# Scatters of empty tiles to pad rows of their own, with a wait count from a table

## The diff under test

Each empty tile scatters to a block of 128 pad rows of its own; the output tensor has seven more such blocks, cleared during the attention. There is a semaphore per scatter buffer (three) instead of one. A table holds for every tile the count to wait for on the scatter just ahead: zero for an empty tile. Every tile still waits for the scatter two before it. The count of waits passed (`adds_landed`) and the copy of the row numbers move ahead of the wait for the tile's result, and `y_final(t)` waits for one more of that count.

```diff
-PAD_ROWS = P
+USED_TILES = N_ASSIGN // P
+PAD_ROWS = P * (1 + N_SLOT_TILE - USED_TILES)
...
-        POOL_DMA_SEMS = ["xg0", "xg1", "xg2", "added"]
+        POOL_DMA_SEMS = ["xg0", "xg1", "xg2", "added0", "added1", "added2"]
...
+            def clear_pads():
+                pads = out_t[N_TILE + 1:N_TILE + PAD_ROWS // P, :, :].rearrange("t p d -> p t d")
+                sp.dma_start(pads, zero_rows[:, 0:D].unsqueeze(1).broadcast_to([P, PAD_ROWS // P - 1, D]))\
+                    .then_inc(L["zero_out"], 16)
...
+                if (i, s) == (1, 0):
+                    clear_pads()
...
-            sp.wait_ge(L["added"], N_SLOT_TILE * 16)
+            for n in range(UNROLL):
+                sp.wait_ge(L[f"added{n}"], N_SLOT_TILE // UNROLL * 16)
...
+            count(add_pad[:, 0:USED_TILES], [[0, USED_TILES]], 0, 0)
+            count(add_pad[:, USED_TILES:N_SLOT_TILE], [[P, N_SLOT_TILE - USED_TILES]], P, 0)
+            count(add_pad[:, N_SLOT_TILE:], [[0, SLOT_COLS - N_SLOT_TILE]], 0, 0)
+            count(add_turn[:, :, :], [[16, (N_SLOT_TILE + 5) // UNROLL], [0, UNROLL]], 0, 0)
...
-            def add(t, n):
-
-
+            def add(t, n, turn):
+
+
+                earlier_adds = pool.value_load(tile_tab[0:1, 5, bass.ds(t, 1)], min_val=0,
+                                               max_val=N_SLOT_TILE // UNROLL * 16)
+                pool.wait_ge(L[f"added{(n + UNROLL - 1) % UNROLL}"], earlier_adds)
+                pool.wait_ge(L[f"added{(n + 1) % UNROLL}"], (turn + n // 2) * 16)
+                pool.nop().then_inc(S["adds_landed"], 1)
+                pool.tensor_copy(add_row[n][:, :], slot_add[:, bass.ds(t, 1)]).then_inc(S["pool_link"], 1)
+                pool.wait_ge(S["pool_link"], times(t + 21))
                 pool.wait_ge(S["y_done"], times(t + 1))
-                pool.nop().then_inc(S["adds_landed"], 1)
-                pool.tensor_copy(add_row[n][:, :], slot_tok[:, bass.ds(t, 1)]).then_inc(S["pool_link"], 1)
-                pool.wait_ge(S["pool_link"], times(t + 17))
                 pool.nop().then_inc(S["pool_waited"], 1)
                 pool.indirect_dma_start(out, bass.IndirectOffsetOnAxis(add_row[n][:, :], 0), y_out[n][:, :], None,
                                         bounds_check=N_TOK + PAD_ROWS - 1, compute_op=ALU.add)\
-                    .then_inc(L["added"], 16)
+                    .then_inc(L[f"added{n}"], 16)
...
+            pool.wait_ge(S["adds_known"], times(1))
             with pool.Fori(0, N_SLOT_TILE // UNROLL) as i:
...
-                    pool.wait_ge(L["added"], i * (UNROLL * 16) + 16 * n)
-                    add(t, n)
+                    add(t, n, i)
...
+            link(dve.tensor_copy(tab_f[:, 4, :], tab_f[:, 1, :]))
...
-                dve.wait_ge(S["adds_landed"], times(t - 1))
+                dve.wait_ge(S["adds_landed"], times(t))
...
+            link(dve.scalar_tensor_tensor(out=pad_add[:, :], in0=pad_row[:, :], scalar=0.0,
+                                          in1=add_pad[:, :], op0=ALU.is_gt, op1=ALU.mult))
+            link(dve.tensor_tensor(slot_add[:, :], slot_tok[:, :], pad_add[:, :], ALU.add))
+            turns_used = add_turn[:, :, :].rearrange("p a n -> p (a n)")[:, 2:2 + SLOT_COLS]
+            link(dve.tensor_tensor(tile_tab[:, 5, :], turns_used, tab_f[:, 4, :], ALU.mult))
+            dve.nop().then_inc(S["adds_known"], 1)
             with dve.Fori(0, N_SLOT_TILE // UNROLL) as i:
```

More of the change, by code:

```diff
@@ L92, in attention_and_experts @@
         slot_gate = sb("slot_gate", [P, SLOT_COLS], F32)
-        tile_tab = sb("tile_tab", [P, 5, SLOT_COLS], I32)
+        tile_tab = sb("tile_tab", [P, 6, SLOT_COLS], I32)
+        slot_add = sb("slot_add", [P, SLOT_COLS], I32)
+        add_pad = sb("add_pad", [P, SLOT_COLS], F32)
+        add_turn = sb("add_turn", [P, (N_SLOT_TILE + 5) // UNROLL, UNROLL], F32)
         raw = [sb(f"raw{m}", [P, 2 * F_DIM], F32) for m in range(3)]
@@ L171, in attention_and_experts @@
         pad_row = table("pad_row", SLOT_COLS)
-        tab_f = table("tab_f", 4, SLOT_COLS)
+        tab_f = table("tab_f", 5, SLOT_COLS)
+        pad_add = table("pad_add", SLOT_COLS)
         assert place["at"] <= nc.sbuf_usable_end
@@ L208, in attention_and_experts @@
                     "first_gates_done", "til_hot_done",
-                    "slots_read", "tables_done",
+                    "slots_read", "tables_done", "adds_known",
                     "xT_lo_done", "hidden_done", "hT_lo_done", "y_done", "ln1_link", "ln2_link", "gate_taken",
@@ L373, in _ @@
                 sp.wait_ge(L[n], landed(N_TILE // 2))
-            sp.wait_ge(L["zero_out"], landed(2))
-            sp.wait_ge(L["added"], N_SLOT_TILE * 16)
+            sp.wait_ge(L["zero_out"], landed(3))
+            for n in range(UNROLL):
+                sp.wait_ge(L[f"added{n}"], N_SLOT_TILE // UNROLL * 16)
         @block.gpsimd
@@ L422, in _ @@
             count(part_id[:, :], [[1, 1]], N_TOK + 1, 1)
+            count(add_pad[:, 0:USED_TILES], [[0, USED_TILES]], 0, 0)
+            count(add_pad[:, USED_TILES:N_SLOT_TILE], [[P, N_SLOT_TILE - USED_TILES]], P, 0)
+            count(add_pad[:, N_SLOT_TILE:], [[0, SLOT_COLS - N_SLOT_TILE]], 0, 0)
+            count(add_turn[:, :, :], [[16, (N_SLOT_TILE + 5) // UNROLL], [0, UNROLL]], 0, 0)
             pool.memset(before[:, :], 0.0).then_inc(S["pool_link"], 1)
             pool.memset(ones[:, :], 1.0).then_inc(S["pool_link"], 1)
-            pool.wait_ge(S["pool_link"], times(15))
+            pool.wait_ge(S["pool_link"], times(19))
             pool.affine_select(out=before[:, :], in_=before[:, :], compare_op=ALU.is_gt, fill=-1.0, base=0,
                                pattern=[[1, P]], channel_multiplier=-1).then_inc(S["pool_link"], 1)
-            pool.wait_ge(S["pool_link"], times(16))
+            pool.wait_ge(S["pool_link"], times(20))
             pool.nop().then_inc(S["consts_done"], 1)
@@ L551, in _ @@
                 pool.wait_ge(L[f"x2_out{n}"], landed(N_TILE // 2))
-            pool.wait_ge(L["zero_out"], landed(2))
+            pool.wait_ge(L["zero_out"], landed(3))
             pool.wait_ge(L["gates_out"], landed(1))
@@ L560, in gather @@
                 pool.nop().then_inc(S["pool_waited"], 1)
-                pool.indirect_dma_start(xg[n][:, :], None, xn_rows, bass.IndirectOffsetOnAxis(gather_row[n][:, :], 0),
-                                        bounds_check=N_TOK + PAD_ROWS - 1).then_inc(L[f"xg{n}"], 16)
-            def add(t, n):
+                pool.indirect_dma_start(xg[n][:, :], None, xn_rows[0:N_TOK + P, :], bass.IndirectOffsetOnAxis(gather_row[n][:, :], 0),
+                                        bounds_check=N_TOK + P - 1).then_inc(L[f"xg{n}"], 16)
+            def add(t, n, turn):
[6 more added lines that the diff above has]
+                pool.wait_ge(S["pool_link"], times(t + 21))
                 pool.wait_ge(S["y_done"], times(t + 1))
-                pool.nop().then_inc(S["adds_landed"], 1)
-                pool.tensor_copy(add_row[n][:, :], slot_tok[:, bass.ds(t, 1)]).then_inc(S["pool_link"], 1)
-                pool.wait_ge(S["pool_link"], times(t + 17))
                 pool.nop().then_inc(S["pool_waited"], 1)
```

## The program it belongs to

```python
# x: (8, 256, 256); ctx: (8, 256, 256); 16 heads of 16; window 64
x = x + attention(layernorm(x), ctx, ctx, W_proj, b_proj)     # masked where |i - j| > 64
xf = layernorm(x).reshape(2048, 256)
top_v, top_i = top_k(xf @ Wg, 2)                              # Wg: (256, 8)
top_w = softmax(top_v)
h1 = einsum('nd,edf->enf', xf, W1); h3 = einsum('nd,edf->enf', xf, W3)   # f = 1024
y = einsum('enf,efd->end', silu(h1) * h3, W2)
out = x + sum over the two chosen experts of top_w * y
```

## Baseline

| | |
|---|---|
| time, median of 3 runs (lowest to highest) | 605.19 us (604.4 to 605.95) |
| profiled execution | 605.57 us, span 603.9 us |
| TensorE matmul busy | 523.6 us (87%) |
| GpSimd busy | 305.4 us (51%) |
| scatter: 39 issues, issue to landing | median 3.9 us |
| gather: 39 issues, issue to landing | median 2.9 us |
| TensorE busy, 250 to 568 us | 316.91 of 318 us |
| TensorE busy, 576 to 604 us | 10.18 of 28 us |

### Profiler output for the unedited kernel

One profiled execution on the slowest core, in us unless ns is written; L12 is line 12 of the kernel. 1 busy time (PEld: TensorE's weight loads), 2 busy tenths in 40 slices (PEclk: granted clock), 3 DMA queues, 4 the chain that ended last, 5 costly groups with the idle time before them and its releaser, 6 DMA issues.

```text
span 603.9 us, 16307 instructions
## 1 busy us (share of the span) xinstructions
PE 523.6 (87%) x3930; PEld 434.5 (72%) x3931; DVE 333.3 (55%) x1149; ACT 333.1 (55%) x881; POOL 305.4 (51%) x331
## 2 busy tenths in 40 slices
PE   3888888887887258999999999999999999999970
PEld 2666666766765156888888888888888888888860
DVE  4588988888886782433535453343533434333360
ACT  2799998998995006245564733634624633343440
POOL 6546666666651134534567665555653563332322
PEclk9999999999999568999999999999999999999995
DMA  7633233233111341621627263163442122212111
GB/s 214 207 88 86 74 89 93 77 93 94 46 36 41 80 165 48 204 32 18 224 38 235 35 227 53 40 204 44 148 105 35 18 35 35 35 18 35 26 17 18
DMA packets 39115, 51.48 MB, mean 85 GB/s; under 512 B 5568, under 2 KB 33728, under 8 KB 39072
## 3 DMA queue, kind: packets, MB, share of 16 engines
q1 hardware_dynamic: 31584, 40.59, 22.0%
q0 software_dynamic: 7488, 10.39, 10.3%
HBM read 41.32 MB, written 9.64 MB: 84 GB/s over the span
## 4 chain that ended last, share of the span: by engine, by line
PE 59%; DVE 4%; issue 2%; DMA 1%; POOLq 0%; DVEq 0%; ACT 0%; POOL 0%; ACTq 0%
PE ps L1254 34%; PE ps L1268 11%; PE ps L1270 6%; PE ps L1312 5%; PE ps L1231 1%; DMA out_dram<-y_out,add_row 1%; DVE row_hot L955 1%; PE ps L1147 0%; POOLq L48 0%; DVE til_hot L949 0%; DVE upto L925 0%; DVEq L990 0%; DVE row_f L953 0%; PE ps L1133 0%; ACT y_small L690 0%
## 5 line engine op out<-in xcount | busy, mean ns | idle before, releaser
L1254 PE MATMUL ps<-wts,xT 128*128 x896 | 215.5, 396 | 3.2 <-DVE xT L995 2.2
L1254 PEld LDWEIGHTS ps<-wts,xT 128*128 128x128 f32 x896 | 166.6, 189 | 37.2 <-issue 4.1
L629 ACT ACTIVATE probs<-masked,neg_max 128x192 f32<-128x192 f32 x256 | 112.8, 446 | 6.0 <-DVE neg_max L780 6.0
L1268 PE MATMUL ps<-wts,hT 128*128 x298 | 109.9, 408 | 4.3 <-DVE hT L1039 4.3
L1024 DVE TENSOR_TENSOR hidden<-ps,gated 128x512 f32<-128x512 f32 x78 | 53.1, 690 | 104.7 <-PE ps L1254 63.2
L1270 PE MATMUL ps<-wts,hT 128*128 x298 | 83.9, 282 | 0.0
L524 POOL TENSOR_TENSOR wts<-raw,wts 128x2048 f32 x14 | 64.5, 4606 | 35.0 <-DVE wts L1011 18.5
L572 POOL DMA_INDIRECT out_dram<-y_out,add_row x39 | 62.5, 1602 | 36.1 <-POOL add_row L569 36.1
L780 DVE CUSTOM_DVE_ANT_0 masked<-ps,mask 128x192 f32<-128x192 f32 x256 | 75.9, 352 | 7.1 <-PE ps L1079 4.3
L714 ACT ACTIVATE gated<-ps 128x512 f32<-128x512 f32 x78 | 45.9, 597 | 54.3 <-PE ps L1254 53.3
L1268 PEld LDWEIGHTS ps<-wts,hT 128*128 128x128 f32 x298 | 56.1, 188 | 16.7 <-issue 5.2
(11 more groups left out here) (153 smaller groups left out, 759.9 us busy)
## 6 DMA issues: line engine op xcount, KB each, us to landing
raw<-in_L_ffn_W_dram SPq DMA_DIRECT2D x24, 1024.0 KB, 5.4
v_in<-in_ctx_dram SPq DMA_DIRECT2D x16, 256.0 KB, 4.3
x_in<-in_x_dram SPq DMA_DIRECT2D x16, 128.0 KB, 2.1
k_in<-in_ctx_dram SPq DMA_DIRECT2D x16, 128.0 KB, 2.2
x_res<-in_x_dram SPq DMA_DIRECT2D x16, 128.0 KB, 2.8
out_dram<-x SPq DMA_DIRECT2D x16, 128.0 KB, 1.7
xn_rows_dram<-xn SPq DMA_DIRECT2D x16, 128.0 KB, 1.7
xg<-xn_rows_dram,gather_row POOLq DMA_INDIRECT x39, 2.9
```

The costliest lines, as they stand in the source:

```text
L629: ins = act.activation(probs[g][:, a // 2, :, a % 2, :], masked[g][:, a, :].rearrange("p (j c) -> p j c", j=3), ACT.Exp, scale=-1.0, bias= ...
L1254: ins = pe.matmul(ps_h[:, m, a, :], xT[n][:, x_part, c, :], w[:, part, c, HALF * a:HALF * a + HALF], start=first or not whole, stop=last)
L1268: pe.matmul(ps_out[:, :], hT[n][:, 0, c, :], w[:, c, :, :].rearrange("p a n -> p (a n)"), start=(c == cs[0]), stop=False)
```

## A guess before measuring

The prediction took TensorE to bound the loop over slot tiles and the last two empty tiles' chained scatters to bound the end. It summed 605.19 - 3.1 + 0.3 = 602.4 us, range 601.1 to 604.5.

## On the chip

The kernel needs nearly the same time, 0.44% less.

| | before | after |
|---|---|---|
| time, median of 7 runs each (lowest to highest) | 605.68 us (604.4 to 607.66) | 602.77 us (600.22 to 604.64) |
| profiled execution, its span | 605.57 us, 603.9 us | 604.64 us, 603.0 us |
| end of the last result to the last scatter's issue | 591.52 to 595.63: 4.11 us | 593.82 to 594.70: 0.88 us |
| scatter, issue to landing, median | 3.9 us | 3.8 us |

After over before is 0.9956, with a 95% interval of 0.9937 to 0.9975: 2.9 us faster. The profiled execution after is the longest of its seven, so its times of day at the end may be compared with those of before only as distances.

What follows compares the result with a forecast made beforehand.

Steps and rivals of the forecast that it cites:

- the right wait: Program end: the empty tiles' scatters no longer wait for the one ahead; last issue at about 592.5, 3.1 us less.
- the slip at a change of expert: In the expert loop, a result waits for GpSimd's weight split and slips some 2.6 us; no loss expected.
- The early row copy: At the last tile, the row copy is made ahead of the result: result to issue 1.0 us instead of 1.3.
- The added work: One more table copy, 0.2 us, and perhaps 0.1 us from four small counts at the start; the rest falls into idle time.
- the half of the step that spoke of slack: At expert changes, TensorE has 1 us of slack; outgrown by 0.8 us at all seven, 5.6 us return, time 608.0.

## Looking back

### Why the prediction was right, and the step that failed

**The gain was forecast from the right wait.** The prediction, 602.4 us, said that the program ends on the scatters of the last two tiles, which hold no tokens, each held until the one ahead has landed, and that without this wait the last issue comes right behind the last result, 3.1 us earlier. The distance from the end of the last result to the last issue fell from 4.11 to 0.88 us, 3.2 us. The cause is the wait count of the empty tiles: with only that count put back to the full one, and all else of the change kept, the distance was 3.86 us and the time 605.22 us, 1.0002 of the kernel before (0.9987 to 1.0017). The changed kernel takes 602.77 us, 0.9956 (0.9937 to 0.9975). That interval makes the gain 1.5 to 3.8 us: it bears out a gain of some 3 us, and that the forecast time lies within 0.4 us of the median is in part luck. What the traces show closely is the distance.

**Why one wait costs 3 us at the end and is covered in the loop.** In the loop a full tile takes TensorE 9.38 us and a scatter lands in 3.8 us: its landing is covered. Before the change the results of the two empty tiles came 3.53 and 3.89 us behind the result ahead (583.62, 587.15 and 591.04), while their scatters could be issued only every 5.1 us: two landings of 3.73 and 3.67 us, each with a row copy and an issue behind it, took longer than the compute of those tiles. The Trainium skill ("DMA: Bandwidth & Descriptors", section "Anatomy of one DMA — SWDGE (gpsimd) path") puts some 2.0 us of fixed time on a DMA that GpSimd issues, most of it the receipt of the write, plus bytes over 436 GB/s; for these 128 KB that makes an estimate of 2.3 us. The trace differs, and the measurement decides: the first of the two took 3.73 us from issue (585.42) to landing (589.15), GpSimd's issuing instruction alone was 1.57 us of it, the packets moved from about 587.5 to 588.9 us, and only some 0.3 us lay behind the last of them.

**The early row copy was a small term.** For making the copy of the row numbers ahead of the result, the prediction took 1.0 us from result to issue instead of 1.3; it was 0.88. With the copy back behind the result it was 1.25 us, and the kernel took 602.29 us, no slower than with the early copy. So the 0.37 us is seen in the trace and lost in the noise of the time.

**The added work.** The forecast was 0.3 us, of which 0.2 for one more table copy and 0.1 for four small counts at the start. The table copy lengthened the stretch from the slot numbers to the first gate from 6.12 us (219.88 to 226.00) to 6.35 us (221.80 to 228.15), as forecast. The added counts held GpSimd for 0.67 us at the start, with no wait of TensorE behind them to be seen, so no run shows the 0.1 us. The clearing of the seven added pad blocks, issued at 60.76 us, landed in 6.0 us amid the attention, and the profiled execution after the change lagged the one before by the same around it: by 1.74 us at a step of GpSimd ahead of it (`q_ln`, 57.17 against 55.43), by 1.78 behind it (68.23 against 66.45). Of that lag 1.24 us came up at the start, behind a load that landed later; whether the change has a part in it stays open (see the last section). All that the change adds can't be large: with only the wait count put back, the kernel took between 0.8 us less and 1.0 us more than the kernel before, by the interval.

**What failed: the slip at a change of expert.** The prediction said that each result now waits until GpSimd is through the weight split of 4.6 us (a low half of the next expert's weights), and so comes some 2.6 us late, with 1 us of slack left at TensorE. No result came late: all 39 waited last for ScalarE's half of the result. The instruction that gives leave has no data of its own, and it was carried out at 295.0, while the split ahead of it in GpSimd's program still ran (294.38 to 299.00); the result was written at 296.74. What can hold this count back is a wait ahead of it, not the data work ahead of it. The Trainium skill says of two Pool instructions ("GPSIMD Engine Reference", section 2.1, Instruction dispatch) that the completion of one gates whatever waits on its semaphore and does not hold back the next. The trace agrees for this count, by its 295.0 inside the split. Moved behind the row copy and the wait for it, the count held VectorE for 3.70 us, where in the changed kernel the wait had been 1.14: a slip of 2.56 us, at six changes of expert and not at the seven that the prediction named. Even then the kernel took 603.19 us and the tile period was unchanged, so the half of the step that spoke of slack was right: 1.16 us were left (hT work ended at 299.48, TensorE took it up at 300.64). The total came out although this step missed, because the slip was priced at nothing either way.

### What to carry to other kernels

Look at the end of a program by itself: a wait that the loop covers (9.38 us of compute for a landing of 3.8 us) can be the whole of the end, when the last pieces of work are short. A wait that guards a conflict can be lifted for just those pieces that are given their own rows, and what it is worth is at most the distance from the last result to the last issue (4.11 us here, of which 3.2 went), not the length of the landings that it removes. Before pricing a handshake as "behind" some long instruction of its engine, see in the trace whether it waits for that instruction's data or only for its place in the program.

### What the runs showed of the hardware that was not expected

The spread of one kernel's runs (4.4 us after the change) is larger than its gain, and the traces show two places where executions differ by about 1 us or more; that these make up the spread is not shown. One is the start: the small load of the router's weights landed 3.8 us after its issue in the kernel before and 5.1 us in the profiled execution after, and the first use behind it began at 10.24 and at 11.48 us. In the three other profiled kernels, all with most of the change in them, it landed after 4.2, 5.3 and 5.5 us. The change touches neither this load nor what waits for it, but with one profiled execution without the change, all four with it being later may or may not be chance. The other is TensorE's granted clock early in the expert loop. The columns of these rows are the stretch and its length; then, for TensorE's matmuls (PE) and weight loads (PEld), VectorE (DVE), ScalarE (ACT) and GpSimd (POOL), the busy us and the number of instructions; then TensorE's granted clock as a share of the upper level, the DMA share and GB/s. This is the changed kernel:

```profile
234.00:237.00 3.00, 1.90 (x12) 1.41 (x10) 0.74 (x2) 2.43 (x3) 1.10 (x1) 1.00 0.00 0
237.00:240.00 3.00, 2.06 (x7) 1.65 (x8) 0.52 (x3) 2.33 (x3) 3.00 (x1) 0.75 0.04 8
240.00:244.00 4.00, 4.00 (x15) 3.20 (x14) 2.09 (x3) 2.85 (x4) 1.63 (x3) 0.76 0.57 175
```

The kernel with the row copy behind the result, same stretches:

```profile
234.00:237.00 3.00, 1.65 (x12) 1.08 (x10) 1.17 (x3) 1.74 (x4) 2.01 (x1) 1.00 0.00 0
237.00:240.00 3.00, 2.31 (x10) 1.88 (x11) 0.70 (x2) 3.00 (x4) 2.68 (x2) 1.00 0.03 8
240.00:244.00 4.00, 4.00 (x21) 3.32 (x20) 2.27 (x2) 2.74 (x4) 1.06 (x1) 1.00 0.78 270
```

In the first the clock was part of the time at the lower of its two levels (1.2 and 2.4 GHz; 0.75 and 0.76 on average), in the second all the time at the upper, after TensorE had been partly idle in both (busy for 1.90 and 1.65 of the 3 us ahead). The second tile's 24 up matmuls took 7.30 us in the first and 5.79 us in the second. The kernel before (7.21 us) and the one with the full count for every tile (7.38 us) had the dip too; the one with the count behind the row copy (5.82 us) did not. Why it comes in one execution and not in another stays open here. It is a difference of 1.5 us between kernels that do the same work there, half of what the change brings.
